# Third attention and quantised feed-forward in one block: first weights quantised and seven tiles aggregated ahead of the last sum, front by four tiles

## The edit

The attention's block is kept open and the feed-forward's first half joins it. The weights' loads are issued in the attention's last group, once the memory that they take is free. VectorE aggregates tiles 0 to 6 and quantises the first batch of weights ahead of the last sum (add_y, now called from the feed-forward); the last tile's aggregation stands between its statistics and its extremes. GpSimd makes the factors in two parts, with the first batch's scale_back between. TensorE turns the first two weight units ahead of the exchange of the extremes. The front goes by four tiles: four are rounded, turned and split, the first half product of unit 0 is made, then two tiles, the first half product of unit 1, two tiles, and the second halves. The attention's semaphores are cleared between the two halves of the feed-forward. The core of the diff:

```diff
-        block = S.block()
+        block = S.joint_block()
+        M.block = block
...
-            def add_y(g, n):
+            def add_y(g, n, aggregate=None):
                 x = M.x[:, n % NB, :]
                 dve.wait_ge(s.y_made, primed(g, N, n + 1))
                 dve.tensor_tensor(x, x, Y, ALU.add).then_inc(s.y_added, 1)
                 if g is LAST and n >= NB:
-                    tile_stats(dve, M, n % NB, s.y_added, primed(g, N, n + 1))
-                    dve.tensor_reduce(M.extremes[:, 0, n % NB:n % NB + 1], x, AX.X, ALU.max)
-                    dve.tensor_reduce(M.extremes[:, 1, n % NB:n % NB + 1], x, AX.X, ALU.min)
+                    dve.wait_ge(s.y_added, primed(g, N, n + 1))
+                    dve.bn_stats(M.stats[:, n % NB, :], x).then_inc(s.late_stats, 1)
+                    if aggregate is not None:
+                        aggregate()
+                    dve.tensor_reduce(M.extremes[:, 0, n % NB:n % NB + 1], x, AX.X, ALU.max).then_inc(s.extreme_found, 1)
+                    dve.tensor_reduce(M.extremes[:, 1, n % NB:n % NB + 1], x, AX.X, ALU.min).then_inc(s.extreme_found, 1)
+
+            M.add_attn2_last = lambda aggregate: add_y(LAST, N - 1, aggregate)
...
-                add_y(g, N - 1)
+                if g is not LAST:
+                    add_y(g, N - 1)
...
+        FRONT = [M.bank[i] for i in (4, 5, 6, 7, 5, 6, 7, 5)]
+        FRONT_FREE = {4: 2, 5: 3, 6: 4, 7: 5}
+        MADE_FIRST = {(0, 0): 1, (1, 0): 2, (0, 1): 3, (1, 1): 4}
...
-            block = F.block()
+            block = M.block
...
+                sp.wait_ge(A2.kvp_made, A2.all_pieces_made)
+                for k in range(8):
+                    load(k)
+                sp.wait_ge(A2.v_turned, A2.all_values_turned)
+                sp.wait_ge(A2.wq_split, A2.all_weights_split)
+                sp.wait_ge(A2.wo_split, A2.all_weights_split)
+                for k in range(8, FIRST_DOWN + 1):
...
+                def factors(first, last, n):
+                    at = slice(first, last)
+                    pool.wait_ge(s.aggregated, last)
+                    pool.tensor_scalar(M.sq[:, at], mv[:, at, 1], LN_EPS, None, ALU.add).then_inc(s.rstd_step, 1)
+                    pool.wait_ge(s.rstd_step, n)
+                    pool.tensor_tensor(rstd[:, at], M.sq[:, at], M.neg_half[:, at], ALU.pow).then_inc(s.rstd_step, 1)
+
+                factors(0, NB - 1, 1)
+                scale_back(pool, s, W, weights[:, slots_of(0), :], 0, 0)
+                factors(NB - 1, NB, 3)
+                pool.wait_ge(A2.y_added, A2.all_added)
...
-                    if u == 0:
+                    if u < 2:
...
+                turn(0)
+                turn(1)
                 cross_out(X)
                 cross_back(X)
-                for b in range(NB):
+
+                def turn_x(b):
                     pe.wait_ge(s.x_int, b + 1)
-                    if b >= 4:
-                        pe.wait_ge(s.x_split, b - 3)
+                    if b in FRONT_FREE:
+                        pe.wait_ge(s.x_split, FRONT_FREE[b])
                     for c in range(KC):
-                        last = pe.transpose(FRONT[b % 4][:, tile_of(c)], xn[:, b, tile_of(c)], M.ident[:])
+                        last = pe.transpose(FRONT[b][:, tile_of(c)], xn[:, b, tile_of(c)], M.ident[:])
                     last.then_inc(s.x_turned, 1)
-                    if b == 3:
-                        turn(0)
-                for u in range(UNITS):
+
+                for b in range(4):
+                    turn_x(b)
+                product(0, 0)
+                for b in range(4, 6):
+                    turn_x(b)
+                product(1, 0)
+                for b in range(6, NB):
+                    turn_x(b)
+                product(0, 1)
+                turn(2)
+                product(1, 1)
+                for u in range(2, UNITS):
...
+                hi(0)
+                hi(1)
...
+                def hi_x(b):
+                    act.wait_ge(s.x_turned, b + 1)
+                    act.activation(M.nT[0][:, :, tile_of(b)], FRONT[b].rearrange("p (c t) -> p c t", c=KC),
+                                   ACT.Copy).then_inc(s.x_hi, 1)
+
+                for b in range(4):
+                    shift_x(b)
+                for b in range(4):
+                    hi_x(b)
+                for b in range(4, NB):
+                    shift_x(b)
+                    if b > 4:
+                        hi_x(b - 1)
+                hi_x(NB - 1)
                 for u in range(UNITS):
-                    if u + 1 < UNITS:
+                    if 1 < u + 1 < UNITS:
...
+                def aggregate(b):
+                    dve.wait_ge(A2.late_stats, b + 1)
                     dve.bn_aggr(mv[:, b, :], M.stats[:, b, :]).then_inc(s.aggregated, 1)
+
+                for b in range(NB - 1):
+                    aggregate(b)
+                quantise(0)
+                M.add_attn2_last(lambda: aggregate(NB - 1))
                 dve.wait_ge(s.aggregated, NB)
+                dve.wait_ge(A2.extreme_found, 2 * NB)
...
                 params(X)
-                for b in range(3, NB):
+                normalise(3)
+                lo(0)
+                for b in range(4):
+                    x_int(b)
+                lo(1)
+                for b in range(4):
+                    lo_x(b)
+                for b in range(4, NB):
                     normalise(b)
-                quantise(0)
-                for b in range(NB):
-                    dve.wait_ge(s.x_shifted, b + 1)
-                    integer_part(dve, xn[:, b, :], xn[:, b, :], q[:, X, 2:3]).then_inc(s.x_int, 1)
-                    if b == 4:
-                        lo(0)
-                    if b:
-                        dve.wait_ge(s.x_hi, b)
-                        dve.tensor_tensor(M.nT[1][:, :, tile_of(b - 1)], FRONT[(b - 1) % 4].rearrange("p (c t) -> p c t", c=KC),
-                                          f32(M.nT[0][:, :, tile_of(b - 1)]), ALU.subtract).then_inc(s.x_split, 1)
-                dve.wait_ge(s.x_hi, NB)
-                dve.tensor_tensor(M.nT[1][:, :, tile_of(NB - 1)], FRONT[(NB - 1) % 4].rearrange("p (c t) -> p c t", c=KC),
-                                  f32(M.nT[0][:, :, tile_of(NB - 1)]), ALU.subtract).then_inc(s.x_split, 1)
-
+                for b in range(4, NB):
+                    x_int(b)
+                    if b > 4:
+                        lo_x(b - 1)
+                lo_x(NB - 1)
                 done = 1
                 for u in range(UNITS):
                     while done <= QUANTISED[u]:
                         quantise(done)
                         done += 1
-                    if u + 1 < UNITS:
+                    if 1 < u + 1 < UNITS:
...
+        M.joint.close()
+        nc.clear_and_free_semaphores(M.attn2_semaphores)
+        M.used_semaphores = [sem for sem in M.used_semaphores if sem not in M.attn2_semaphores]
+        nc.all_engine_barrier()
```

More of the change, by code:

```diff
@@ L1911, in attn2_stage @@
         s.oT_split, s.y_added, s.y_made, s.wo_split = S.sems("oT_split y_added y_made wo_split", by_sync=to_prime)
-        s.x_aggregated, s.x_step, s.x_factor_ready = S.sems("x_aggregated x_step x_factor_ready")
+        s.x_aggregated, s.x_factor_step = S.sems("x_aggregated x_factor_step")
         s.x_normed, s.x_turned, s.x_hi, s.x_split = S.sems("x_normed x_turned x_hi x_split")
+        s.late_stats, s.extreme_found = S.sems("late_stats extreme_found")
+        M.attn2 = s
+        s.all_pieces_made = primed(GROUPS - 1, 2 * NB // 2, 2 * NB // 2)
+        s.all_weights_split = primed(GROUPS - 1, 2 * QUAD, 2 * QUAD)
+        s.all_values_turned = nth(GROUPS - 1, 4, 4)
+        s.all_added = primed(GROUPS - 1, N, N)
         xn = ([M.raw_o[:, b * D:(b + 1) * D] for b in range(4)]
@@ L1917, in attn2_stage @@
         FRONT = M.bank[2:6]
+        M.attn2_semaphores = list(M.used_semaphores)
         PROJ = M.bank[0:2]
         SC, PT, O, Y = M.psum[:, 2:4, :], M.psum[:, 4:6, :], M.bank[6], M.bank[7]
-        block = S.block()
+        block = S.joint_block()
+        M.block = block
         scores = SC.rearrange("p j (h k) -> p (j h) k", k=KEYS)
@@ L2168, in _ @@
             pool.wait_ge(s.x_aggregated, 4)
-            pool.tensor_scalar(M.sq[:, 4:NB], M.mv[:, 4:NB, 1], LN_EPS, None, ALU.add).then_inc(s.x_step, 1)
-            pool.wait_ge(s.x_step, 1)
-            pool.tensor_tensor(M.factor[:, 4:NB], M.sq[:, 4:NB], M.neg_half[:, 4:NB], ALU.pow).then_inc(s.x_factor_ready, 1)
+            pool.tensor_scalar(M.sq[:, 4:NB], M.mv[:, 4:NB, 1], LN_EPS, None, ALU.add).then_inc(s.x_factor_step, 1)
+            pool.wait_ge(s.x_factor_step, 1)
+            pool.tensor_tensor(M.factor[:, 4:NB], M.sq[:, 4:NB], M.neg_half[:, 4:NB], ALU.pow).then_inc(s.x_factor_step, 1)
             def lo_wq(g, quad, h):
@@ L2263, in _ @@
                 lo_x(b)
-            dve.wait_ge(s.x_factor_ready, 1)
+            dve.wait_ge(s.x_factor_step, 2)
             for b in range(4, 6):
```

(85 more changed lines are left out.)

## What the kernel has to compute

```python
x = x + _L2_xattn_ref(_layernorm(x), ctx_4096, Wq, Wk, Wv, Wo)      # third attention
x = x + _L2_ffn_ref(_layernorm(x), w_gate, w_up, w_down)            # quantised feed-forward
...
def block_qdq_weight(w, block=32, bits=4):        # weights: one scale for each 32 numbers of a row
    wb = w.reshape(out_f, in_f // block, block)
    scale = max(max(|wb|, axis=-1) / 7, 1e-12)
    return clip(round(wb / scale), -8, 7) * scale

def act_qdq(x, bits=16):                          # activations: one scale for the whole tensor
    mn, mx = min(min(x), 0), max(max(x), 0)
    scale = max((mx - mn) / 65535, 1e-12)
    zp = clip(round(-mn / scale), 0, 65535)
    return (clip(round(x / scale) + zp, 0, 65535) - zp) * scale

def _L2_ffn_ref(x, w_gate, w_up, w_down):
    wg, wu, wd = (block_qdq_weight(w) for w in (w_gate, w_up, w_down))
    xq = act_qdq(x)
    up, gate = act_qdq(xq @ wu.T), act_qdq(xq @ wg.T)
    gate = act_qdq(gate * fixed_qdq(sigmoid(gate), 1 / 65536))
    return act_qdq(gate * up) @ wd.T
```

## The kernel as it stood

| | before |
|---|---|
| time, median of three (lowest to highest) | 2356.07 us (2352.62 to 2357.95) |
| time of the profiled execution | 2356.22 us |
| its span | 2354.4 us |
| PE busy, share of the span | 2166.3 us, 92% |
| DVE busy, share of the span | 1536.5 us, 65% |
| ACT busy, share of the span | 1129.4 us, 48% |
| POOL busy, share of the span | 332.2 us, 14% |
| mean granted TensorE clock | 0.96 |

### Its profile

The page is one execution under the profiler, slowest core; times in us unless marked ns, Lnnn a source line. Parts: engine busy times, 40 slices in busy tenths (PEclk is TensorE's granted clock), DMA queues, the critical chain, the costliest instruction groups (busy, mean ns, idle before and its releaser), DMA issues. The chain is left out here.

```text
span 2354.4 us, 34945 instructions
## 1 busy us (share of the span) xinstructions
PE 2166.3 (92%) x12134; PEld 1809.9 (77%) x12134; DVE 1536.5 (65%) x3119; ACT 1129.4 (48%) x3304; POOL 332.2 (14%) x437
## 2 busy tenths in 40 slices
PE   6999999999999999999899999999999689899933
PEld 5888888888878887888788888888888467746721
DVE  6666666666754346668456456456466678897699
ACT  5665655555532224664254354354354233765443
POOL 1222222222210000000011011011010011001100
PEclk9999999999999999999999999999999889989976
DMA  4100110010031100000001001001000120011000
GB/s 162 46 19 28 46 46 19 28 46 19 1 117 48 36 27 1 1 27 28 36 28 37 19 28 36 19 28 36 19 19 1 60 75 13 36 36 39 1 1 36
DMA packets 26741, 79.33 MB, mean 34 GB/s; under 512 B 3552, under 2 KB 9440, under 8 KB 21216
## 3 DMA queue, kind: packets, MB, share of 16 engines
q1 hardware_dynamic: 26592, 77.31, 9.5%
HBM read 75.20 MB, written 2.10 MB: 33 GB/s over the span
## 5 line engine op out<-in xcount | busy, mean ns | idle before, releaser
L57 PE MATMUL banks<-m_nT_hi,o_wide_hi 128*128 128x256 f32 (+1 forms) x800 | 263.7, 330 | 1.4 <-DVE m_nT_lo L365 1.4
L58 PE MATMUL banks<-m_nT_lo,o_wide_hi 128*128 128x256 f32 (+1 forms) x800 | 256.8, 321 | 0.0
L59 PE MATMUL banks<-m_nT_hi,o_wide_lo 128*128 128x256 f32 (+1 forms) x800 | 256.6, 321 | 0.0
L57 PEld LDWEIGHTS banks<-m_nT_hi,o_wide_hi 128*128 128x128 f32 x800 | 150.5, 188 | 17.2 <-DVE m_nT_lo L365 1.8
L58 PEld LDWEIGHTS banks<-m_nT_lo,o_wide_hi 128*128 128x128 f32 x800 | 150.7, 188 | 15.1
L59 PEld LDWEIGHTS banks<-m_nT_hi,o_wide_lo 128*128 128x128 f32 x800 | 150.4, 188 | 13.2
L2135 ACT ACTIVATE o_wide_hi<-banks 128x1024 fp32r<-128x1024 f32 x64 | 65.8, 1028 | 142.4 <-PE banks L1992 142.4
L670 ACT ACTIVATE a_probs<-a_probs,a_neg_max 128x128 f32<-128x128 f32 x256 | 99.8, 391 | 59.4 <-DVE a_neg_max L819 59.4
L2236 DVE TENSOR_TENSOR o_wide_lo<-banks,o_wide_hi 128x1024 fp32r<-128x1024 f32 x64 | 78.3, 1224 | 68.9 <-ACT o_wide_hi L2135 68.9
L2107 ACT ACTIVATE a_probs<-banks,a_neg_max 128x256 f32<-128x256 f32 x256 | 117.7, 478 | 9.9 <-DVE a_neg_max L2204 9.9
L57 PE MATMUL banks<-a_w_o_hi,a_oT_hi 128*128 128x512 f32 x288 | 114.5, 398 | 4.4 <-DVE a_oT_lo L1575 2.5
(11 more groups left out here) (490 smaller groups left out, 6392.4 us busy)
## 6 DMA issues: line engine op xcount, KB each, us to landing
o_raw<-in_L_xattn_Wq SPq DMA_DIRECT2D x16, 1024.0 KB, 5.0
o_raw_o<-in_L_xattn_Wo SPq DMA_DIRECT2D x16, 1024.0 KB, 4.9
o_raw<-in_L_ffn_Wgu SPq DMA_DIRECT2D x7, 1024.0 KB, 4.9
o_raw_kv<-in_L_xattn_Wkv SPq DMA_DIRECT2D x12, 512.0 KB, 5.6
l_weights<-in_L_ffn_gate_up SPq DMA_DIRECT2D x22, 256.0 KB, 5.8
f_raw_d<-in_L_ffn_Wd SPq DMA_DIRECT2D x7, 512.0 KB, 3.5
l_weights<-in_L_ffn_down SPq DMA_DIRECT2D x11, 256.0 KB, 3.3
m_x<-in_x SPq DMA_DIRECT2D x4, 512.0 KB, 5.2
```

The costliest lines, as they stand in the source:

```text
L57: pe.matmul(out, sh, mh, start=first, stop=False)
L58: pe.matmul(out, sh, ml, start=False, stop=False)
L59: return pe.matmul(out, sl, mh, start=False, stop=last)
```

## Forecast, written ahead of the run

A serial chain, carried mostly by VectorE, was taken to set the time around the change. About 9 us gained by the third unit, less about 0.8 given back, were summed to 8.3 us: 2347.8 us, between 2343.0 and 2352.2.

## Timing with the edit

New time over old: 0.9966, so close to no change.

The changed kernel took 2345.48 us (median of five, 2342.84 to 2347.76), the kernel before in the same comparison 2353.98 us (2352.62 to 2357.95). The ratio is 0.9966, with a 95% interval of 0.9955 to 0.9977, so 5.4 to 10.6 us of 2353.98 are gained.

What follows compares the result with a forecast made beforehand.

Steps and rivals of the forecast that it cites:

- The quantisation fits into VectorE's idle 4.85 us ahead of the last sum: Before the last sum: the first batch's quantisation, 3.8 us, and seven aggregations just fit into VectorE's idle 4.85 us.
- 2.9 us less from the last sum to the rescaled extremes: Last sum to rescaled extremes, 6.84 us: taking out the block seam and the late aggregation saves an estimated 2.9 us.
- VectorE leaves the front 6.4 us earlier: End of the front: without quantisation in it, VectorE leaves near 1895 instead of 1901.4, a gain of 6.4 us.
- The first four tiles let a product start early, so the wait of the first unit's peaks (2.27 us) goes: Behind the front: half of the first unit's product is made early, so its peaks' 2.27 us wait for copies goes.
- About 9 us at the third unit, which stay: Start of the third unit: about 9 us gained in all; the order from there is as before, so they stay.
- The prediction's own terms (6.4, 2.27 and 0.7 us): Gains up to the third unit: front left earlier 6.4, peaks' wait gone 2.27, one weight split moved forward 0.7 us.
- 0.8 us are given back at the seam inside the feed-forward: Seam inside the feed-forward: clearing the attention's semaphores moves there and gives back about 0.8 us.
- forecast sum of 8.3 us: Whole kernel: net gain of 8.3 us, after about 0.8 us given back at the feed-forward's inner seam.
- The rival, a clock that stays low under the broken-up products for five halves, 14 us: Feed-forward products: TensorE's clock stays low for five halves more, 14 us lost, time 2362 us; chance of slower 0.04.

## Review

### Why the prediction was right, and where it was not

The main cause of the gain is that the first weights' quantisation went out of the serial chain between the attention's last sum and the feed-forward's products, into time in which VectorE had stood idle. In a kernel with the joined block and the eight tiles in one row, putting that quantisation ahead of the last sum, with the turning and splitting of those weights, brought the first product of the third unit of 128 weight rows 7.29 us closer to the last sum (42.92 to 35.63 us), and the kernel took 2344.48 us instead of 2352.31. The removed seam and the early aggregation, which both have, gave 3.80 us of that interval (46.72 in the kernel before, 42.92), and the front by four tiles 0.36 us on top (35.63 to 35.27).

- **The quantisation fits into VectorE's idle 4.85 us ahead of the last sum.** Right: it ended at 1865.67 and VectorE was idle for 0.62 us more before the sum. From the last group's first key copy to the last output copy, under the early loads, the changed kernel lost 0.25 us against the kernel before, and the three kernels that each take back a part of the change between a gain of 0.1 and a loss of 0.45. The room is not always there, though: in the execution of the kernel that keeps only the joined block, its early loads and the early aggregation, the output projection ahead of the last sum ran at a granted clock of 1.00 instead of 0.50, and VectorE had only 1.96 us idle, into which 3.8 us don't fit.
- **2.9 us less from the last sum to the rescaled extremes.** Right in kind, too small: 3.73 us (6.84 to 3.11). What the estimate did not name is GpSimd's power: for the eight tiles together it took 1.67 us, for the last tile alone 0.58, so it was through under VectorE's search for the extremes, and VectorE's wait of 1.99 us for it went as well.
- **VectorE leaves the front 6.4 us earlier.** Too small: 9.1 us (33.32 to 24.23 after the last sum). Taking the quantisation out of a front of eight tiles gave 6.7 us there (29.67 to 22.97), not only its own 3.8: the first weights were also turned and split before the front, and the fifth tile no longer waited 2.70 us behind that.
- **The first four tiles let a product start early, so the wait of the first unit's peaks (2.27 us) goes.** This is the step that failed. The product did start early (13.9 us after the last sum instead of 32.5) and the peaks' wait did shrink to 0.16 us, but the gain was paid for: VectorE stood still for 3.02 us in the front, until TensorE had made the half product and turned the next tile. With eight tiles in a row it left the front 1.26 us sooner, and the third unit started only 0.36 us later. The price is in part the clock's: the half product took 4.22 us at a mean of 0.65, and 2.90 us at 1.00 in the kernel with the quantisation put back behind the last sum, 1.32 us less.
- **About 9 us at the third unit, which stay.** 11.45 us were measured, and they stood almost whole (11.1 us) at the end of the up products. The prediction's own terms (6.4, 2.27 and 0.7 us) come to 9.4; its sum of 8.3 uses 9.1 of them.
- **0.8 us are given back at the seam inside the feed-forward.** 0.68 us were. Not foreseen were a further 1.25 us in the down product, where the granted clock was 0.61 in a stretch that had 0.76 before, and about 0.5 us on the way there. The change leaves the work of the down product and its order as they were. So the forecast sum of 8.3 us is near the measured 8.5 (and the 9.0 from the last sum to the end in the traces) by luck in part, because two mis-sizings met: 2.4 us too little gained and about 1.6 us too little given back.
- **The rival, a clock that stays low under the broken-up products for five halves, 14 us.** It came in part, for two of them. The first half product of the first unit ran its first seven of twelve multiplications at the lower clock, and its 1.32 us more reached the third unit, because VectorE stood behind it: from the first product to the end of the front it was 10.37 us, and 9.05 in the kernel with the quantisation put back, where that half product ran at 1.00. In all it is a tenth of the 14 us. The second half product of the second unit ran in a stretch at 0.60 after TensorE had waited 2.65 us for weights, and was 4.4 us long (1896.79 to 1901.21) instead of 2.80. At most 0.42 us of that reached the third unit, because VectorE was still splitting its weights. Nor is a half product twice as long at half the clock: its multiplications started 0.43 us apart at the lower level and 0.23 at the upper, 1.8 times.

When the quantisation was put back behind the last sum, it was held likely to cost about 1.5 us beyond its own 3.8, because VectorE's rounding stands still while GpSimd scales the weights back. The third unit came only 3.63 us later (38.90 after the last sum), but that is no sign against it: the first product came 4.91 us later, and 1.32 us were won back by the clock. The stall is there: with GpSimd scaling, the roundings of the first four tiles took 3.32 us from the first start to the last end, and 2.38 us (1874.45 to 1876.83) in the changed kernel, where GpSimd had nothing to do. With the eight tiles in a row, two roundings took 2.53 us beside GpSimd's 2.08 us of scaling, ending 0.29 us behind it (1883.82 and 1883.53), where one by itself took 0.47. By the Trainium skill, "SBUF — State Buffer", section "SBUF: two separate sides", the port pair that VectorE and GpSimd share is an exclusive lock: between a GpSimd instruction and a VectorE instruction that needs the pair, the one that comes second blocks for the whole instruction of the other. The two ends agree with this. Not every such stall is paid for: in that row of eight it was 2.45 us from the first rounding to the first split tile with the stall and 2.32 us without, as ScalarE's copy of the first tile took nearly as long to come.

### What to carry to other kernels

Where an engine waits for one last sum, look for work of the next stage that doesn't need it and is no longer than the wait: it can be worth its own length and also what hangs on its result (here 7.3 us from 3.8 us of quantisation). Two rearrangements that remove the same wait don't add up; each by itself gave 7.3 and 4.0 us here, both 7.7, and 1.3 of the missing 3.7 us are one half product at the lower clock. An early start on TensorE that stands in program order ahead of what the critical engine waits for can cost as much as it brings, the more so where its products come while the clock is still low (4.22 us instead of 2.90 here).

### What the runs showed of the hardware that was not expected

The last sum, which all five profiled kernels reach through the same instructions but for the loads of the last group and what VectorE does in its idle time just ahead of the sum, came at 1863.79, 1866.30, 1868.06, 1868.11 and 1871.59 us: a spread of 7.8 us, nearly as large as the gain. A part of it arises in the first 60 us. This window of the kernel before (stretch, length, busy of PE, PEld, DVE, ACT and POOL, clock, DMA share, GB/s) had a mean clock of 0.86:

```profile
40.00:60.00 20.00, 20.00 (x104) 17.27 (x105) 11.73 (x22) 11.57 (x47) 4.58 (x8) 0.86 0.01 1
```

With eight tiles in a row and the early quantisation the same window was granted 0.98, and already ahead of it the same copy of the context stood at 30.84 instead of 33.77. The clock stood at 0.50 through the thinly filled front and rose under the products. The Trainium skill, "TensorE: Matmul & The Clock Gate", section "What's actually happening", has the clock follow how busy TensorE has been recently. The traces agree in that, but in the down product, where TensorE was busy for 4.15 of 7 us, one trace stayed at 1.00 while another, with 4.85 us, had 0.61. What decides between them is not shown here. Two spans can therefore differ by several us without any cause in a change (23 executions of the kernel before took 2345.47 to 2360.71 us), and an interval that begins at a mark just ahead of the change (here the last sum) is the better measure, though the clock can differ inside it too, as the 1.32 us show.
